# Routing steps spread over the schedule and expert weights held stationary, in a two-layer decoder on one core

**Profiler page.** The page is one execution under the profiler, slowest core; times in us unless marked ns, Lnnn a source line. Parts: engine busy times, 40 slices in busy tenths (PEclk is TensorE's granted clock), DMA queues, the critical chain, the costliest instruction groups (busy, mean ns, idle before and its releaser), DMA issues.

```text
span 2076.1 us, 47099 instructions
## 1 busy us (share of the span) xinstructions
PE 1621.4 (78%) x15534; PEld 1145.4 (55%) x15534; DVE 1381.5 (67%) x3920; ACT 945.0 (46%) x2410; POOL 946.5 (46%) x1823
## 2 busy tenths in 40 slices
PE   4998988988889937766636888858889888875970
PEld 2666666666666625545534666636666565553650
DVE  2585767757677643336677999957777888854641
ACT  2464545645555415541134777624444444432430
POOL 4454645647556440018842444414454556531017
PEclk9996878869788658995555555558876989866995
DMA  4000000000000002222200000000000000001113
GB/s 153 6 13 15 17 15 18 17 12 21 17 19 14 13 24 62 70 65 67 66 21 1 1 0 0 1 16 15 13 17 20 16 20 20 10 11 36 41 49 103
DMA packets 92770, 57.79 MB, mean 28 GB/s; under 512 B 15456, under 2 KB 89056, under 8 KB 92128
## 3 DMA queue, kind: packets, MB, share of 16 engines
q1 hardware_dynamic: 86496, 43.32, 7.2%
q0 software_dynamic: 6144, 12.60, 2.0%
HBM read 33.19 MB, written 22.68 MB: 27 GB/s over the span
## 4 chain that ended last, share of the span: by engine, by line
PE 54%; POOL 15%; issue 11%; DVE 8%; ACT 4%; SPq 4%; DMA 2%; DVEq 0%; POOLq 0%; ACTq 0%
PE bank L987 11%; PE bank L1011 10%; PE bank L1001 9%; POOL big L682 4%; PE bank L936 4%; PE bank L1080 3%; POOL rstd L602 3%; PE bank L1020 2%; PE bank L929 2%; PE bank L959 2%; POOL h L608 2%; PE bank L1095 2%; POOL unused_pool L592 2%; PE bank L1145 2%; PE bank L960 2%
## 5 line engine op out<-in xcount | busy, mean ns | idle before, releaser
L1001 PE MATMUL bank<-ident,big 128*128 128x128 f32 x1408 | 273.5, 337 | 27.6 <-ACT big L800 25.1
L599 POOL TENSOR_TENSOR veps<-mv,eps 128x1 f32<-128x1 f32 (+1 forms) x256 | 49.4, 193 | 509.1 <-DVE mv L1199 501.2
L1011 PEld LDWEIGHTS bank<-vb,big 128*64 128x64 f32 x5632 | 237.9, 174 | 77.8 <-issue 45.2
L1011 PE MATMUL bank<-vb,big 128*64 128x18 f32 (+1 forms) x5632 | 259.1, 240 | 23.8 <-ACT big L809 12.5
L1231 DVE TENSOR_REDUCE rmax<-bank 128x8 f32<-128x512 f32 (+1 forms) x320 | 202.2, 632 | 107.9 <-PE bank L987 106.0
L809 ACT ACTIVATE big<-bank 128x512 f32<-128x512 f32 (+1 forms) x384 | 208.7, 558 | 118.8 <-PE bank L1001 115.6
L987 PE MATMUL bank<-kown,qk 32*64 32x256 f32 (+1 forms) x2560 | 236.3, 445 | 26.2 <-DVE kown L1215 7.4
L800 ACT ACTIVATE big<-big 128x512 f32<-128x512 f32 (+1 forms) x384 | 224.7, 590 | 46.9 <-DVE big L1233 42.0
L1001 PEld LDWEIGHTS bank<-ident,big 128*128 128x128 f32 x1408 | 205.6, 175 | 56.7 <-ACT big L800 40.3
L1233 DVE TENSOR_TENSOR big<-bank,rmax 128x512 f32<-128x512 f32 (+1 forms) x320 | 204.2, 638 | 11.0
L592 POOL TENSOR_TENSOR unused_pool<-eps 128x1 f32<-128x1 f32 x412 | 81.3, 197 | 195.9 <-DMA scratch_out<-o 133.3
(11 more groups left out here) (268 smaller groups left out, 3572.1 us busy)
## 6 DMA issues: line engine op xcount, KB each, us to landing
h<-scratch_rows SPq DMA_DIRECT2D x108, 64.0 KB, 1.7
scratch_out<-o SPq DMA_DIRECT2D x108, 64.0 KB, 1.6
scratch_mid<-xres SPq DMA_DIRECT2D x96, 64.0 KB, 1.6
xin<-scratch_mid SPq DMA_DIRECT2D x96, 64.0 KB, 1.8
ctxin<-in_ctx SPq DMA_DIRECT2D x64, 64.0 KB, 1.9
w_f_w<-in_f_w SPq DMA_DIRECT2D x3, 1024.0 KB, 7.0
xin<-in_x SPq DMA_DIRECT2D x32, 64.0 KB, 1.8
w_f_wv<-in_f_wv SPq DMA_DIRECT2D x1, 2048.0 KB, 7.6
```

What stands on the lines that cost most here:

```text
L1001: last = nc.tensor.transpose(bank[2 * t + n][:, c * P:(c + 1) * P], P_(t)[:, j * P:(j + 1) * P], ident[:, :])
L1011: last = nc.tensor.matmul(lo(t)[64 * b:64 * b + 64, j * W:(j + 1) * W], PT(t)[:, j * P + 64 * b:j * P + 64 * b + 64], vb[:, b, j], start=T ...
```

**Timings so far.**

| what | value |
|---|---|
| median of three runs | 2069.83 us (2066.19 to 2073.96) |
| the profiled execution's own time | 2077.91 us |
| its span in the trace | 2076.1 us |
| busy over the span: PE, DVE, ACT, POOL | 78%, 67%, 46%, 46% |
| mean granted TensorE clock | 0.746 |

**Reference program.**

```python
# layer 0: two of eight experts
probs = jax.nn.softmax(xf @ router_w, axis=-1)
rw, sel = jax.lax.top_k(probs, 2)
rw = rw / rw.sum(axis=-1, keepdims=True)
h = jax.nn.gelu(jnp.einsum('nc,ecf->enf', xf, w1e), approximate=False)   # F = 256
y_all = jnp.einsum('enf,efc->nec', h, w2e)
...
# layer 1: one of four experts
expert_idx = jnp.argmax(h @ router_w, axis=-1)
gv = h @ expert_wv[e]                                                    # 2 x 512
gate_raw, value = jnp.split(gv, 2, axis=-1)
y = gate_raw * jax.nn.sigmoid(gate_raw) * value @ expert_proj[e]
```

**Modification.** Three things. The routing, until now three blocks on VectorE (choose, ranked, places), becomes one named step for each instruction, with a place of its own in the table; each waits for the one before it. The step "scores" becomes two, scores0 and scores1. TIMES and BEAT have a new order for A, M0, B, C and M1. In the experts the first product takes the weights as the stationary operand and the transposed rows as the moving one, so that its result lies transposed and the second transposition (hid) goes with its copy; the copy of the second product's result to SBUF moves from VectorE to ScalarE, and the weights' semaphore gets a name of its own.

```diff
-        ("store", 0, dict(sp=72.331)), ("collect", 0, dict(act=73.408)), ("choose", 0, dict(dve=74.154)),
-        ("ranked", 0, dict(dve=75.388, pe=74.394)), ("places", 0, dict(dve=81.922)),
-        ("scatter", 0, dict(pool=86.023)), ("scatter", 1, dict(pool=107.868)), ("scatter", 2, dict(pool=117.436)),
-        ("scatter", 3, dict(pool=141.747))],
...
+        ("norm", 3, dict(pool=66.188)), ("store", 0, dict(sp=66.371)), ("first", 0, dict(dve=66.648)),
+        ("sole", 0, dict(dve=66.667)), ("strike", 0, dict(dve=66.964)), ("most", 1, dict(dve=68.349)),
+        ("below", 1, dict(dve=68.925)), ("mark", 1, dict(dve=69.132)), ("first", 1, dict(dve=69.330)),
+        ("ranks", 0, dict(act=73.728, pe=70.187)), ("ranked", 0, dict(dve=73.314, pe=70.495)),
+        ("sole", 1, dict(dve=71.028)), ("chosen", 0, dict(dve=71.499)), ("odds", 0, dict(dve=75.942)),
+        ("collect", 0, dict(act=78.505)), ("share", 0, dict(dve=82.280)), ("rest", 0, dict(dve=83.468)),
...
+        ("rows_out", 0, dict(dve=114.569)), ("scatter", 0, dict(pool=121.474)), ("scatter", 1, dict(pool=128.385)),
+        ("scatter", 2, dict(pool=134.129)), ("scatter", 3, dict(pool=134.534))],
     PH_M0: [
-        ("load", 0, dict(sp=0.00)), ("rows", 0, dict(pe=3.39, act=3.81)), ("weights", 0, dict(dve=2.84)),
-        ("up", 0, dict(pe=4.83, act=5.91)), ("hid", 0, dict(pe=6.73, act=6.94)),
-        ("down", 0, dict(pe=8.29, dve=9.64)), ("store", 0, dict(sp=10.34))],
+        ("load", 0, dict(sp=0.000)), ("rows", 0, dict(pe=2.000, act=3.330)), ("up", 0, dict(pe=4.134, act=5.733)),
+        ("weights", 0, dict(dve=4.159)), ("down", 0, dict(pe=5.768, act=7.704)), ("store", 0, dict(sp=8.004))],
...
-BEAT = {PH_A: 17.500, PH_M0: 2.176, PH_Q: 3.800, PH_B: 8.300, PH_C: 14.000, PH_M1: 3.724, PH_O: 2.200}
+BEAT = {PH_A: 15.000, PH_M0: 1.600, PH_Q: 3.800, PH_B: 8.300, PH_C: 12.000, PH_M1: 2.900, PH_O: 2.200}
...
-                if name == "scores":
+                if name in ("scores0", "scores1"):
+                    side = int(name[-1])
...
                     if name == "up":
-                        pe.wait_ge(S["slot_y"][t], at("slot_y", 0, "weights"))
+                        pe.wait_ge(S["slot_w"][t], at("slot_w", 0, "weights"))
                         pe.wait_ge(S["slot_act"][t], at("slot_act", 0, "rows"))
-                        for i in range(up // min(up, 512)):
-                            n = min(up, 512)
-                            last = nc.tensor.matmul(bank[2 * t + i][:, 0:n], hT[:, t],
-                                                    expert_w[:, t, i * n:(i + 1) * n], start=True, stop=True)
+                        for i in range(up // P):
+                            last = nc.tensor.matmul(bank[2 * t + i // 4][:, i % 4 * P:(i % 4 + 1) * P],
+                                                    expert_w[:, t, i * P:(i + 1) * P], hT[:, t], start=True, stop=True)
                         last.then_inc(S["slot_ps"][t], 1)
-                    if name == "hid":
+                    if name == "down":
...
                         for i in range(F // P):
-                            last = nc.tensor.transpose(lo(t)[:, i * P:(i + 1) * P], big[:, t, i * P:(i + 1) * P],
-                                                       ident[:, :])
-                        last.then_inc(S["slot_ps"][t], 1)
-                    if name == "down":
-                        pe.wait_ge(S["slot_act"][t], at("slot_act", 0, "hid"))
-                        for i in range(F // P):
-                            last = nc.tensor.matmul(hi(t)[:, 0:C], big[:, t, 1024 + i * P:1024 + (i + 1) * P],
+                            last = nc.tensor.matmul(hi(t)[:, 0:C], big[:, t, i * P:(i + 1) * P],
...
-            def routing(phase, r, name):
+            def routing(phase, r, name, s_):
...
+                place = STEPS[phase].index((name, s_))
+                if place > 0:
+                    v.wait_ge(route, route_at(phase, r, place - 1))
+                elif phase == PH_C or not (isinstance(r, int) and r == 0):
+
+                    v.wait_ge(route, route_at(phase, r, -1))
+                if name == "most":
+                    if s_ == 0:
+                        for lane in range(G):
+                            v.wait_ge(S["logits"][lane], counter(phase, r)("logits"))
+                    ins = nc.vector.tensor_reduce(top_, src, AX.X, ALU.max)
...
+                if name == "rows_out":
+                    v.wait_ge(collected, r + (R + 1 if phase == PH_C else 1))
+                    ins = nc.vector.tensor_copy(row_idx[:, :, 0:K], row12[:, :, 0:K])
+                ins.then_inc(route, 1)
...
-                    if name == "down":
-                        if not (isinstance(r, int) and r == 0):
-
-                            v.wait_ge(S["slot_out"][t], counter(phase, r - 1)("slot_out"))
-                        v.wait_ge(S["slot_ps"][t], at("slot_ps", 0, "y"))
-                        nc.vector.tensor_copy(o[:, t], hi(t)[:, 0:C]).then_inc(S["slot_y"][t], 1)
```

On ScalarE the copy of the result takes the place of the copy of the hidden rows:

```diff
-                    if name == "hid":
-                        act.wait_ge(S["slot_ps"][t], at("slot_ps", 0, "hid"))
-                        nc.scalar.activation(big[:, t, 1024:1024 + m["F"]], lo(t)[:, 0:m["F"]], ACT.Copy)\
-                            .then_inc(S["slot_act"][t], 1)
+                    if name == "down":
+                        if not (isinstance(r, int) and r == 0):
+
+                            act.wait_ge(S["slot_out"][t], counter(phase, r - 1)("slot_out"))
+                        act.wait_ge(S["slot_ps"][t], at("slot_ps", 0, "y"))
+                        nc.scalar.activation(o[:, t], hi(t)[:, 0:C], ACT.Copy).then_inc(S["slot_y"][t], 1)
```

More of the change, by code:

```diff
@@ L94 @@
     "logits": {PH_A: seq(1), PH_Q: seq(1), PH_C: seq(1)},
-    "slot_ps": {PH_M0: seq(1, "rows", "up", "hid", "y"), PH_M1: seq(1, "rows", "up", "hid", "y")},
-    "slot_act": {PH_M0: seq(1, "rows", "act", "hid"), PH_M1: seq(1, "rows", "act", "hid")},
-    "slot_y": {PH_M0: seq(1, "weights", "y"), PH_M1: seq(1, "weights", "hid", "y")},
+    "slot_ps": {PH_M0: seq(1, "rows", "up", "y"), PH_M1: seq(1, "rows", "up", "y")},
+    "slot_act": {PH_M0: seq(1, "rows", "act"), PH_M1: seq(1, "rows", "act")},
+    "slot_w": {PH_M0: seq(1, "weights"), PH_M1: seq(1, "weights", "hid")},
+    "slot_y": {PH_M0: seq(1), PH_M1: seq(1)},
     "loaded": {PH_A: seq(2), PH_Q: seq(1), PH_C: seq(2), PH_O: seq(1)},
@@ L107 @@
 DMA = ("loaded", "stored", "gathered", "slot_in", "slot_out")
-ROUTE = {PH_A: 25, PH_C: 13}
-CHOSEN = {PH_A: 11, PH_C: 5}
-RANKED = {PH_A: 12, PH_C: 6}
+PICK = ("most", "below", "mark", "first", "sole")
+COUNT = (("keep_rows", 0), ("count", 0), ("taken", 0), ("taken_bf", 0), ("rows_out", 0))
+STEPS = {
+    PH_A: (*((n, 0) for n in PICK), ("strike", 0), *((n, 1) for n in PICK), ("chosen", 0), ("ranked", 0),
+           ("odds", 0), ("share", 0), ("rest", 0), ("keep_w", 0), ("own_row", 0), ("at_row", 0), ("own_row", 1),
+           ("at_row", 1), *COUNT),
+    PH_C: (*((n, 0) for n in PICK), ("chosen", 0), ("ranked", 0), ("own_row", 0), ("at_row", 0), *COUNT),
+}
+ROUTE = {phase: len(steps) for phase, steps in STEPS.items()}
+CHOSEN = {phase: steps.index(("chosen", 0)) for phase, steps in STEPS.items()}
+RANKED = {phase: steps.index(("ranked", 0)) for phase, steps in STEPS.items()}
+SECOND = STEPS[PH_A].index(("most", 1))
 TABLE = {PH_M0: 28, PH_M1: 28 + 9 + 24}
@@ L152 @@
     PH_A: [
[L153 to L175, removed]
@@ L176 @@
-        ("norm", 3, dict(pool=70.502)), ("base", 3, dict(pool=71.331)), ("ranks", 0, dict(pe=71.750, act=74.887)),
-        ("store", 0, dict(sp=72.331)), ("collect", 0, dict(act=73.408)), ("choose", 0, dict(dve=74.154)),
-        ("ranked", 0, dict(dve=75.388, pe=74.394)), ("places", 0, dict(dve=81.922)),
-        ("scatter", 0, dict(pool=86.023)), ("scatter", 1, dict(pool=107.868)), ("scatter", 2, dict(pool=117.436)),
-        ("scatter", 3, dict(pool=141.747))],
+        ("load", 0, dict(sp=0.000)), ("stats", 0, dict(dve=2.000, pool=13.215)),
@@ new lines @@
+        ("rows", 0, dict(pe=7.222, act=13.728)), ("project", 0, dict(pe=11.311, act=16.447)),
+        ("scores0", 0, dict(pe=13.283)), ("scores1", 0, dict(pe=13.341)), ("norm", 0, dict(pool=13.491)),
+        ("own", 0, dict(dve=15.341)), ("base", 0, dict(pool=15.926)), ("shift0", 0, dict(dve=16.024)),
+        ("shift1", 0, dict(dve=16.537)), ("softmax0", 0, dict(act=17.719)),
+        ("turn0", 0, dict(pe=18.655, act=21.088)), ("softmax1", 0, dict(act=19.384)),
+        ("turn1", 0, dict(pe=19.519, act=23.156)), ("weigh", 0, dict(pe=21.608, dve=21.496)),
@@ new lines @@
+        ("turn_o", 0, dict(pe=24.305, act=27.277)), ("output", 0, dict(pe=24.744, dve=27.976)),
+        ("stats", 1, dict(dve=28.722, pool=31.818)), ("rows", 1, dict(pe=29.513, act=32.237)),
+        ("project", 1, dict(pe=30.776, act=34.054)), ("own", 1, dict(dve=31.121)), ("shift0", 1, dict(dve=32.846)),
```

(151 more changed lines are left out.)

70 lines of the change are left out of this document (21 added, 49 removed).

**Estimate beforehand.** TensorE, at a clock lowered by idle stretches, was taken to pace A and C. 2070 - 120 (A) - 55 (C) - 5 (M1) = 1890, plus a little for new waits: 1895 us, 8 times in 10 between 1815 and 1990.

**Outcome.** Change in run time: +1.3%.

| | before | after |
|---|---|---|
| median | 2068.01 us (2063.60 to 2073.96, four runs) | 2095.67 us (2084.03 to 2105.95, four runs) |
| span of the profiled execution | 2076.1 us | 2091.3 us |
| mean granted clock | 0.746 | 0.733 |

After against before: 1.013, 95% interval 1.0069 to 1.0191. The kernel became slower by 1.3%; 1895 us (1815 to 1990) and a faster kernel had been forecast. The experiments' ratios further down are to seven new runs of the kernel before (median 2073.96 us, 2050.10 to 2090.41), and all ratios here leave out executions in the slower of the chip's two states.

The account below looks back on a forecast made before the run.

Parts of the forecast that it names:

- C should have lost 55 us: Stage C: a group goes from 58 to 52 us as the clock returns, with a shorter drain; 55 us less.
- The strongest counter-case named: Stage A: new gaps hold the clock at 0.50 longer, 10 us a group, about 2110 us; any slower kernel 0.06.
- A stands once in each group of four tiles because it waits for the routing: Stage A: spreading the routing shortens TensorE's idle stretch; a group goes from 89 to 74 us, 120 us in all.
- The second dip: Stage A, around 240 and 330 us: the clock falls after ScalarE's wait for the scatter; more room before collect shortens it.
- the second term: Stage A: at the full clock, about 13.6 matmuls per us, a group's 925 matmuls need 68 us.
- M0: SyncE sets the pace with its transfers, no gain: Stage M0: SyncE sets 1.9 us a slot, a load 1.34 us after each store, left as it is; 0 us.
- M1: four transposes a slot go, and the first product takes sixteen passes instead of four, 5 us: Stage M1, TensorE full: fewer transposes against more passes, about 0.15 us in each of 36 slots, 5 us less.
- B keeps its time: Stage B: limited by DVE and a clock of 0.50, it does not change; 0 us.

**Why the prediction was wrong.**

**The main cause of the slower kernel is the new order of stage C, which makes TensorE's clock fall in tile after tile.** C took 592.1 us against 522.8: 69 us more, where the other stages together gave 55 us back. TensorE was busy 88.5% of C's steady part after and 88.9% before, but its granted clock was 0.67 to 0.71 in windows of 80 us, where it had been 0.76 to 0.85. In each tile (128 rows) three of its short waits, 0.40 to 0.60 us each, now stand within five microseconds; the clock falls from 1.00 to 0.50 (2.4 to 1.2 GHz) at the end of them, and the next ten microseconds of dense work go at half rate. Three runs show it as a cause. Twelve unused bf16 matmuls for each tile put into those waits, with the order unchanged, brought the clock of C from 0.69 to 0.97, C to 502.6 us and the kernel from 2095.67 to 1998.53 us. The same twelve put where TensorE doesn't wait left the clock near 0.7 and C at 645.0 us (one run). With the old order in C alone the clock of C was 0.82 over 1420 to 1740 us, C took 522.0 us and the kernel 2022.16 us. The Trainium skill, in "TensorE: Matmul & The Clock Gate", section "What's actually happening", says that "the default state is throttled, and activity releases the throttle"; the two runs with extra matmuls agree in so far as activity in the gaps held the clock, while activity elsewhere did not.

Point by point:

- *C should have lost 55 us, because spreading the routing would leave fewer and shorter gaps and the clock would return.* This step failed in its sign: C took 69 us more. That the new order leaves fewer and shorter gaps was taken from the change's outline and not from TensorE's order; over 320 us of C TensorE was idle 35 us before and 37 after. Nor does the total of idle time set the clock: with the waits filled it was 36 us, and the clock 0.97. The routing isn't where C's gaps are: with its steps put back into two blocks C took 606.0 us. The gaps stand at the router's transposition, the first attention's last product and the first projection.
- *The strongest counter-case named was that the new order makes other gaps, with the clock low for longer.* That mechanism happened, but in C and not in A, and 6% for any slower kernel was far too small a chance. Its price was added up wrongly, too: 10 us in each of eight groups, with the 5 us gained in M1, gives about 2145 us and not 2110.
- *A stands once in each group of four tiles because it waits for the routing; without that the clock comes back and a group takes 74 us, 15 less, 120 in all.* The first step that failed is the reading of the wait. The gap of 2.8 to 3.7 us was marked "issue", which names no engine; it was put down to the routing because the routing happens once in a group. But so does the turn of the loop. The ranks, TensorE's step that needs the routing, ran at 420.56 us in the trace before, without a wait and 23 us ahead of the gap at 443.69; after the change they ran some eleven microseconds ahead of it, after 0.47 us. When A's loop was begun at another step the gap moved with its beginning. So the change left the gap in place: from the first such gap to the last a group took 87.6 us after the change, mean of five, and 88.9 before (83.3 to 85.7 in four later traces with the same A). The second dip, where ScalarE had waited for the scatter, did go; it had been 2.5 us of idle time. The clock did come back in part: over 160 to 600 us it was 0.79 before, 0.83 after and 0.85 to 0.89 in those four. But the second term failed as well: four tiles at the full clock had been put at 68 us, and a tile now takes 17.9 us there, 71.7 for four, where it had been 16.8. Most of the 18 us that A gained lie ahead of its steady part: the first gap stands at 155 us instead of 174.
- *M0: SyncE sets the pace with its transfers, no gain.* The load follows the store by 1.20 us where it had been 1.34, and the stage gained 8 us, 0.1 us for each of 72 slots. That fits the bound; no run tries it.
- *M1: four transposes a slot go, and the first product takes sixteen passes instead of four, 5 us.* The mechanism was right, the size was not: 18 us. Its own terms give 4 times 0.12 less 0.20, which is 0.28 us a slot and 10 us for 36 slots, not 0.15 and 5. And a pass had been put at 0.13 us, from a group of eight at 1.06 us, whose time holds the end of the last one. At 361 passes in 40.00 us it is 0.111 us, and a slot takes 2.79 us instead of 3.16: 13 of the 18 us.
- *B keeps its time.* Q and B together gave 10 us; no run asks why.

What stays open: which property of those six microseconds tips the clock. The kernel before has gaps of much the same length (TensorE idle 35 us in the 320 us of C, 37 after), and kept the clock for 33 us on end.

**What to carry to other kernels.**

Equal busy shares of TensorE can hide a seventh of its work, so compare matmuls and granted clock in the same stretch: here 88.9% and 88.5% busy went with 2983 and 2573 matmuls. The Trainium skill, "Trainium Kernel Development and Optimization", section "Performance Expectations", warns that matmul busy time is a bad metric for how close a kernel is to roofline, and gives pipelining as the reason; these rows agree about the metric, but what it hid here is the clock. When an order is rearranged, look at where TensorE's short waits come to stand together; if they can't be parted, matmuls whose result nobody reads, put into the waits and nowhere else, may pay, as here with 97 us. And a wait marked "issue" that returns once in each loop should be held against the loop's first step, and against the packets of the instruction queue, before it is put down to the data.
